# Two more bank additions of each chunk as accumulating DMAs in a recommendation tower

## What was changed

The set of additions that go out as accumulating DMAs grows from five to all seven in chunks 0 to 6. GpSimd issues 49 instead of 35 of them and loses 14 additions of 128x1024. The last chunk, the order of the additions and all waits are as before.

```diff
-DMA_ADDS = (0, 1, 2, 3, 6)
+DMA_ADDS = (0, 1, 2, 3, 4, 5, 6)
```

## The program it belongs to

```python
e = stack([tbl_f[ids[:, f]] for f in range(32)], axis=1)   # (1024, 32 fields, 32 dims), f32
def cin(x0, filters):            # filters: (1024, 128) and (4096, 128)
    prev, outs = x0, []
    for W in filters:
        z = einsum('bhd,bmd->bhmd', x0, prev)
        cur = relu(einsum('bpd,pn->bnd', z.reshape(b, h * m, d), W[0]))
        prev = cur
        outs.append(cur)
    return sum(concatenate(outs, axis=1), axis=-1)          # (1024, 256)
h = concatenate([cin(e, (filter_0, filter_1)), dense_ctx], axis=1)
h = maximum(h @ W_top1 + b_top1, 0)
h = maximum(h @ W_top2 + b_top2, 0)
y = h @ W_top3
```

## Baseline

| What | Before |
|---|---|
| Median of 3 runs | 266.07 us (265.69 to 268.74) |
| Profiled execution, its own time | 267.72 us |
| Its span, slowest core (core 0) | 265.5 us |
| Spans of all 8 cores | 257.5 to 265.5 us |
| TensorE matmul busy | 246.9 us (93%) |
| VectorE busy | 216.1 us (81%) |
| ScalarE busy | 200.8 us (76%) |
| GpSimd busy | 158.6 us (60%) |
| Queue of GpSimd's DMAs (q0) | 7856 packets, 15.21 MB, 34.1% of 16 engines |
| Additions of scaled banks by DMA, 512 KB | 21 |
| Additions of scaled banks by DMA, 256 KB | 14 |

### Its profile

The page is one execution under the profiler, slowest core; times in us unless marked ns, Lnnn a source line. Parts: engine busy times, 40 slices in busy tenths (PEclk is TensorE's granted clock), DMA queues, the critical chain, the costliest instruction groups (busy, mean ns, idle before and its releaser), DMA issues. The chain is left out here.

```text
span 265.5 us, 3842 instructions; the slowest of 8 cores (257.5 to 265.5 us)
## 1 busy us (share of the span) xinstructions
PE 246.9 (93%) x1021; PEld 192.2 (72%) x1021; DVE 216.1 (81%) x591; ACT 200.8 (76%) x678; POOL 158.6 (60%) x123
## 2 busy tenths in 40 slices
PE   7369996959999999999999999999999999989997
PEld 6247874847878877888688868886888687858585
DVE  1348979944999689987998799879986999669991
ACT  2427888457996899599959995999589978968721
POOL 0754846544469745984588557852755174979630
PEclk9959989997988999899999989989989999999999
DMA  6472623995693759485948494849483147220000
GB/s 158 145 140 90 216 76 110 239 249 142 112 280 95 150 101 274 88 163 94 272 93 169 83 270 104 155 86 273 108 165 69 26 64 139 51 52 0 0 2 0
DMA packets 19417, 33.86 MB, mean 128 GB/s; under 512 B 2242, under 2 KB 8772, under 8 KB 19396
## 3 DMA queue, kind: packets, MB, share of 16 engines
q0 software_dynamic: 7856, 15.21, 34.1%
q1 hardware_dynamic: 10964, 17.04, 19.6%
q10 hardware_dynamic: 576, 1.38, 1.9%
HBM read 18.02 MB, written 0.92 MB: 71 GB/s over the span
## 5 line engine op out<-in xcount | busy, mean ns | idle before, releaser
L634 DVE SCALAR_TENSOR_TENSOR acc_dve<-ring,ecol,acc_dve 128x128 f32<-128x128 f32 x448 | 123.1, 342 | 22.0 <-PE ring L825 15.7
L472 ACT ACTIVATE scaled_t<-ring,ecol 128x128 f32<-128x128 f32 x384 | 110.5, 403 | 32.9 <-PE ring L825 19.4
L823 PE MATMUL ring<-f1l,c0h 128*128 128x512 f32 x256 | 105.6, 413 | 0.9 <-ACT scaled_t L472 0.7
L825 PE MATMUL ring<-f1h,c0l 128*128 128x512 f32 x256 | 104.0, 406 | 0.0
L824 PE MATMUL ring<-f1h,c0h 128*128 128x512 f32 x256 | 103.9, 406 | 0.0
L823 PEld LDWEIGHTS ring<-f1l,c0h 128*128 128x128 f32 x256 | 50.4, 197 | 19.0 <-ACT scaled_t L472 4.7
L346 POOL DMA_DIRECT2D acc_pool<-scaled_t x35 | 36.5, 1050 | 40.9 <-ACT scaled_t L472 35.2
L348 POOL TENSOR_TENSOR acc_pool<-acc_pool,scaled_t 128x1024 f32<-128x1024 f32 (+2 forms) x28 | 49.7, 1776 | 16.4 <-DMA acc_pool<-scaled_t 12.9
L825 PEld LDWEIGHTS ring<-f1h,c0l 128*128 128x128 f32 x256 | 50.4, 197 | 11.3
L824 PEld LDWEIGHTS ring<-f1h,c0h 128*128 128x128 f32 x256 | 50.5, 197 | 10.5
L472 ACT ACTIVATE acc_pool<-ring,ecol 128x128 f32<-128x128 f32 x128 | 41.2, 399 | 0.0
(11 more groups left out here) (111 smaller groups left out, 183.5 us busy)
## 6 DMA issues: line engine op xcount, KB each, us to landing
acc_pool<-scaled_t POOLq DMA_DIRECT2D x21, 512.0 KB, 5.3
eshift<-scratch SPq DMA_DIRECT2D x28, 256.0 KB, 4.8
e<-scratch SPq DMA_DIRECT2D x21, 256.0 KB, 4.8
acc_pool<-scaled_t POOLq DMA_DIRECT2D x14, 256.0 KB, 9.3
w_raw<-in_w SPq DMA_DIRECT2D x5, 256.0 KB, 4.8
scratch<-emb SPq DMA_DIRECT2D x14, 64.0 KB
w_raw<-in_w ACTq DMA_DIRECT2D x3, 256.0 KB, 8.4
w_raw<-in_wt SPq DMA_DIRECT2D x1, 768.0 KB
```

Of the source, the lines that this page charges most:

```text
L472: one = nc.scalar.activation(into, ring[:, bank, x * N:(x + 1) * N], ACT.Copy, scale=ecol[:, c, k * F + h + x:k * F + h + x + 1])
L634: nc.vector.scalar_tensor_tensor(out=acc, in0=t, scalar=e, in1=acc, op0=ALU.mult, op1=ALU.add).then_inc(mac_done, 1)
L823: pe.matmul(o, ch, f1l[:, h:h + HPB], start=True, stop=False)
L825: pe.matmul(o, cl, f1h[:, h:h + HPB], start=False, stop=True).then_inc(filled, 1)
```

## Measured

Run time went up by 4.4%.

The changed kernel takes 278.38 us (278.19 to 280.09, four runs) beside 266.56 us (265.69 to 268.74) for the kernel before: ratio 1.0445, 95% interval 1.0368 to 1.0522. It is slower by 4.4%. The forecast was 268.5 us, with a range up to 273.5. Some executions of any of these kernels run several per cent longer, with one die at a lower granted clock; the times compared here leave them out.

The account below looks back on a forecast made before the run. The prediction took TensorE to bound the middle chunks and the border of chunks 6 and 7 to have no slack. It added 2.4 us for the border and nothing elsewhere: 266.07 + 2.4 = 268.5 us, range 264.5 to 273.5.

Parts of the forecast that it names:

- TensorE set the pace in the middle chunks: Middle chunks: TensorE busy for all 28.00 us between 144 and 172 us, other compute engines with 3 to 9 us idle.
- nothing wait for GpSimd's additions: Each chunk: the two 2.4 us additions taken from GpSimd are time that nothing waits for, so removing them gains nothing.
- expected nothing in the middle: Middle chunks: a chunk's last addition is issued long before its reader, so no loss, though DMA share rises from 0.70 towards 0.9.
- transfers crowding each other: Every chunk: crowded DMA transfers could hold ScalarE, giving 274 us; the slower outcome had chance 0.20.
- the likeliest case: Whole kernel: a time within 2%, given chance 0.75, around the predicted 268.5 us.
- the same chain: Chunk 0: additions where j waits for j-2, with little slack as at the border; nothing added to the sum.
- the border of chunks 6 and 7: Between chunks 6 and 7: no slack, addition 6 lands 1.5 to 3 us later, taken as 2.4 us, moving the end equally.
- The term that was too large: Border of chunks 6 and 7: addition 6, issued about 0.4 us later than before, lands at 236 to 238.

## Afterwards

### Why the prediction was wrong

**The main cause.** The changed kernel takes 278.38 us instead of 266.56 because its 14 added transfers of 512 KB load the DMA engines (share in a middle stretch 0.70 to 0.85) and so make a transfer land later that was there before, the accumulating DMA of addition 2 (6.4 instead of 4.7 us). ScalarE needs its slot for addition 6, VectorE needs ScalarE's next banks, TensorE needs their ring banks. The middle chunks' period grows from 27.17 to 28.40 us, all of it between the joining and ScalarE's last scaled bank of the chunk (13.08 to 14.32 us, the rest 14.09 and 14.08). The four middle intervals lose 5.6 of the 11.5 us by which the mean span of the cores grew; 4.9 are lost in the opening and 1.0 at the last border. With the same number of equal transfers added to the kernel before, which no real work reads or waits for, and with every addition in its order and place, the period was 30.93 us, the loss in the same segment, and the kernel took 288.06 us. With additions 4 and 5 as DMAs of 64 KB instead of 512 KB, the rest of these two additions left out, it took 267.76 us, ratio 1.0003.

**How the load reaches addition 2.** The added transfers of a chunk are never under way beside its addition 2, since addition 4 waits for addition 2 and the joining ahead of it waits for those of the chunk before. They hold up the input loads. The rows gathered for a later chunk are stored and loaded back, and the loads wait for the store to land: 3.5 us after its issue before, 7.4 us in the changed kernel. The loads then start 6.3 us instead of 10.3 us ahead of the joining, and are not through when addition 2 is issued 5.6 us behind it. In the kernel with the 64 KB additions 4 and 5 the four middle periods out of 24 whose loads started equally late (6.3 to 6.8 us ahead) took 27.64 to 29.03 us; the other 20 took 26.98 to 27.29 us. A late start is not the only way: with the unread transfers added at the end of a chunk the loads start on time, 10.0 us ahead, but with the transfers beside them, and addition 2 landed in 7.9 us.

**The prediction had TensorE set the pace in the middle chunks, and nothing wait for GpSimd's additions.** The second half held: GpSimd lost 20 us of busy time and nobody gained. The first half was read from one core, busy for 28.00 us out of 28.00 at a granted clock of 0.95, and does not hold for the cores together. On core 4 of the same execution, at 1.00, TensorE was busy for 26.76 us of a period of 27.08. A second loop of nearly the same length ran beside it: joining, then 5.6 us to the issue of addition 2, its landing, ScalarE's last scaled bank, the next chunk's start, the halving, the joining. In the kernel before it closed with 0.2 us to spare on core 0 (landing at 143.6, use at 143.80), and so showed no wait; in 15 of 24 middle periods over all cores ScalarE did wait for it, by 0.18 to 1.19 us. When it became longer TensorE did fewer matmuls in the same time (111 for 116) at a clock of 1.00. That with six slots in place of four the kernel before took 261.64 and 264.18 us beside 268.12 points the same way, in two executions only.

**It expected nothing in the middle, though the DMA share rises towards 0.9.** This is the step that failed. The rise was forecast rightly (0.85), and no term was put beside it. I looked only at the transfers that are new, and at the one that ends a chunk, and asked whether that one has slack; the load acts on all the others as well, and one without slack, addition 2, was in the middle of the chunk. The four middle intervals lost 5.6 us where the sum had 0. The case was named as a rival ("transfers crowding each other", 274 us), but priced too low and outside the likeliest case.

**It gave the opening the same chain, and added nothing for it.** That failed too. Up to the second joining 4.9 us were lost (103.96 to 108.86 us, mean of the cores). With the DMAs of 4 and 5 at 64 KB the same stretch took 104.76 us, so most of it comes with those transfers at their full size. Which part is the load and which the chain was not separated there.

**It had the border of chunks 6 and 7 move the end by 2.4 us**, as addition 6 lands later there and ScalarE waits for it. The mechanism was right and the size twice too large. ScalarE went on 1.2 us later behind the joining (19.24 to 20.43 us), and the mean interval of the cores grew by 1.0 us. Addition 6 was issued 0.7 us later, where the prediction had 0.4. The term that was too large is its landing: 236 to 238 for an issue near 230.5 is 5.5 to 7.5 us for a transfer queued behind addition 5, and it landed in about 5.0 us (issue 240.23, ScalarE goes on at 245.28), against 4.6 before. That lateness of addition 6 counts there, without any load, was shown by holding addition 6 back by a wait alone: the border grew by 2.8 us and the kernel took 276.4 us, ratio 1.0357, while the middle intervals grew by 0.3 us each.

**The chain as the cause of all of it**, that is the lateness which additions 4 and 5 hand on to addition 6, is ruled out for the middle by that same run: period 27.40 us, and 13.19 us in the segment where the change has 14.32. An earlier attempt at the same question, with a GpSimd addition of 2.4 us as padding, took 279.88 us and would have passed for proof of the chain; its trace shows, in the middle, VectorE's products at 3.97 us instead of 2.67 and the rest in its place.

**With the waits relaxed.** With six slots the changed kernel took 272.83 us, and the wait moved to VectorE's halving, which needs additions 5 and 6 landed (17.9 us in 6 waits). With the halving moved five banks later as well it took 270.95 us with a period of 26.98 us, at a DMA share of 0.89. So the load is harmless in the middle where nobody stands close behind a transfer. What the tail of the input loads does to addition 2 can be read in the queues (q0 carries GpSimd's DMAs, q1 SyncE's). The Trainium skill, "DMA: Bandwidth & Descriptors", section "Queues, rings and completion order", says that each DMA engine goes round robin between the queues that have work, packet by packet; the trace fits it, as addition 2 (q0) landed in 6.4 us while q1 moved 0.27 MB beside it in the 6.4 us from its issue, and in 4.7 us where q1 moved 0.04 MB in a window of 5.1 us. Those 0.27 MB are the tail of the input loads. The order of single packets was not read.

**What stays open.** No run held back the input loads alone, so how much of the 1.7 us their tail takes is not measured; the four late periods above go with it, but were not set by an edit. The opening's 4.9 us are not divided. The unread transfers at the end of a chunk cost three times what the change costs (3.8 against 1.2 us a period), so the place of a transfer counts as much as its size; a law for it these runs do not give.

### What to carry to other kernels

A row without waits is no slack: for each transfer of a repeating chunk, subtract its landing from the moment of its first use, on every core, and take the smallest such gap as what a higher DMA load may cost before it shows. Here it was 0.2 us on the slowest core and nothing on most others. Adding transfers to a loaded set of DMA engines can have a price on transfers that are already there, also on those that never run beside them but come behind something that they hold up, and the free time of the engine that is relieved does not pay for it. A delay used as an experiment must itself be free of load: look in its trace at whether the operations beside it kept their durations before its time is believed.

### What the runs showed of the hardware

- A GpSimd addition of 128x1024 float32 in SBUF stretched VectorE's two products of 128x512 from SBUF from 1.28 to 2.81 us when they met, while VectorE's multiply-adds, which read PSUM, kept a mean of 340 to 345 ns in all variants. The Trainium skill, "SBUF — State Buffer", section "SBUF: two separate sides", describes a port pair shared by VectorE and GpSimd that one of them holds for a whole instruction, among others when VectorE's operation has two SBUF inputs; the trace agrees with both: the products end at 159.53, 1.15 us behind the end of GpSimd's addition, and only the operation that reads PSUM keeps its time.
- An accumulating DMA from SBUF to SBUF lands in 4.5 to 5 us for 512 KB and 3.7 to 3.8 us for 256 KB where the engines are otherwise quiet (chunks 6 and 7), in 2.5 to 2.9 us for 64 KB, and in 9.3 us for 256 KB in the kernel before (median of 14, most of them beside the input loads).
- A busy share of 100% at a low granted clock is no proof that the period could not be shorter. On core 0 of the kernel before TensorE was busy throughout a period of 27.11 us at 0.92; with six slots and the later halving it was busy throughout one of 26.07 us at 1.00. In the kernel before the two dies had mean clocks of 0.950 and 0.980 and the same median span, 262.6 and 262.8 us.
